# LSTM step of a two-layer recurrence: scan, tanh of c and h taken by halves of the units

### What does this kernel compute?

```python
def step(carry, xw_t):                       # LSTM, xw_t = x_t @ Wx + b
    prev_h, prev_c = carry
    a = xw_t + prev_h @ Wh
    i = sigmoid(a[:, :H]); f = sigmoid(a[:, H:2*H]); o = sigmoid(a[:, 2*H:3*H]); g = tanh(a[:, 3*H:])
    next_c = f * prev_c + i * g
    next_h = o * tanh(next_c)
...
def step(carry, wx_t):                       # spiking layer, wx_t = x_t @ W.T
    ut, st = carry
    ut = a * (ut - st) + (1.0 - a) * (wx_t + st @ Vz)
    st = (ut - 1.0 > 0)
...
x = x + lstm(x, cond_1024, ...)
x = x + spiking(x, cond_1024, ...)
```

### Which lines change?

The scan is two instructions of 6 elements, one for each half of the units, and each is followed by its own tanh of c and its own h; the second half's results of scan and tanh lie in the PSUM bank of g. PE's f product waits for each half of h by itself. Two waits are added that keep g's bank from being written while c_half still reads it.

```diff
@@ -116,12 +116,13 @@
 
         f_ps, i_ps, o_bank = bank("f_ps"), bank("i_ps"), bank("o_ps")
 
+
         pair_ps = ctx.enter_context(nc.psum_tensor("pair_ps", [128, 2, 512], F32))
         unit_ps, g_bank = pair_ps[:, 0], pair_ps[:, 1]
-        it_ps, c_tanh = unit_ps[:, 0:HB], unit_ps[:, 2 * HB:2 * HB + KB]
+        it_ps, c_tanh = unit_ps[:, 0:HB], pair_ps[:, :, 2 * HB:2 * HB + BATCH]
         ig_ps = pair_ps[:, :, 0:HB].rearrange("p n (k r) -> p n k r", r=C)
-        scan_flat = unit_ps[:, HB:HB + 3 * KB]
-        scan = scan_flat.rearrange("p (m s) -> p m s", s=3)
+        scan_flat = pair_ps[:, :, HB:HB + 3 * BATCH]
+        scan = scan_flat.rearrange("p k (b s) -> p k b s", s=3)[:, :, :, 2]
         g_ps, o_ps = (b[:, 0:HALVES * C].rearrange("p (k r) -> p k r", r=C)[:, :, 0:ROWS] for b in (g_bank, o_bank))
 
         rec_ps = bank("rec_ps")
@@ -137,8 +138,8 @@
 
             return s if s else STEPS
 
-        def h_of(slot):
-            return h_pad[:, slot, :, PAD:PAD + BATCH]
+        def h_of(slot, k=slice(0, HALVES)):
+            return h_pad[:, slot, k, PAD:PAD + BATCH]
 
         h_chunk = h_pad[:, 1:STEPS + 1, :, PAD:PAD + BATCH].rearrange("p s k b -> p k s b")
 
@@ -299,14 +300,20 @@
                 elif s == 0:
                     pe.wait_ge(signal, t0)
 
-            pe.wait_ge(h_ready, t + 1)
             gate_set(f_set, 1)
-            product(f_ps, ROWS, lambda k: h_left(slot, k, at), wh_sb, False, F).then_inc(f_summed, 1)
+
+            for k in range(HALVES):
+                pe.wait_ge(h_ready, HALVES * t + k + 1)
+                last = product(f_ps, ROWS, lambda k: h_left(slot, k, at), wh_sb, False, F, halves=(k,))
+            last.then_inc(f_summed, 1)
             gate_set(i_set, 2)
             product(i_ps, ROWS, lambda k: h_left(slot, k, at), wh_sb, False, I).then_inc(i_summed, 1)
             if first and s == 0:
                 pe.wait_ge(g_doubled, 2)
             gate_set(g_set, 4)
+            if s > 0:
+
+                pe.wait_ge(forget_parts, 2 * t + 1)
             product_unit(g_ps, lambda k: h_of(slot)[:, k, :], wh_sb, G, slice(at, at + BATCH)).then_inc(ig_parts, 1)
             gate_set(o_set, 3)
             product_unit(o_ps, lambda k: h_of(slot)[:, k, :], wh_sb, O, slice(at, at + BATCH)).then_inc(o_summed, 1)
@@ -355,8 +362,10 @@
                                            op0=ALU.add, op1=ALU.mult).then_inc(scan_parts, 1)
 
             dve.wait_ge(scan_parts, 2 * (t + 1))
-            nc.vector.tensor_tensor_scan(scan_flat, mul_line, add_line,
-                                         0.0, ALU.mult, ALU.add).then_inc(c_ready, 1)
+            for k in range(HALVES):
+                lanes = slice(3 * BATCH * k, 3 * BATCH * (k + 1))
+                nc.vector.tensor_tensor_scan(scan_flat[:, k, :], mul_line[:, lanes], add_line[:, lanes],
+                                             0.0, ALU.mult, ALU.add).then_inc(c_ready, 1)
 
         def dve_h(dve, s, t0, spiking):
             t = t0 + s
@@ -369,12 +378,13 @@
             if s == 3:
                 turn(o_next[:, :, :], yfo_ps).then_inc(o_turned, STEPS)
 
-            dve.wait_ge(h_parts, 2 * (t + 1))
-            nc.vector.scalar_tensor_tensor(out=h_of(s + 1), in0=gate_o, scalar=1.0, in1=by_half(c_tanh),
-                                           op0=ALU.add, op1=ALU.mult).then_inc(h_ready, 1)
+            for k in range(HALVES):
+                dve.wait_ge(h_parts, (HALVES + 1) * t + k + 2)
+                nc.vector.scalar_tensor_tensor(out=h_of(s + 1, k), in0=gate_o[:, k, :], scalar=1.0, in1=c_tanh[:, k, :],
+                                               op0=ALU.add, op1=ALU.mult).then_inc(h_ready, 1)
 
         def dve_c():
-            nc.vector.tensor_scalar(c_half[:, :], scan[:, :, 2], 0.5, None, ALU.mult).then_inc(forget_parts, 1)
+            nc.vector.tensor_scalar(by_half(c_half[:, :]), scan, 0.5, None, ALU.mult).then_inc(forget_parts, 1)
 
         def dve_prepare(dve, s):
 
@@ -438,15 +448,18 @@
                 act.wait_ge(o_summed, t + 1)
                 nc.scalar.activation(by_half(to[:, :]), o_ps[:, :, lo:hi],
                                      ACT.Tanh, scale=0.25).then_inc(h_parts, 1)
-                act.wait_ge(c_ready, t + 1)
-                nc.scalar.activation(c_tanh, scan[:, :, 2], ACT.Tanh, scale=0.5).then_inc(h_parts, 1)
+                for k in range(HALVES):
+                    act.wait_ge(c_ready, HALVES * t + k + 1)
+                    nc.scalar.activation(c_tanh[:, k, :], scan[:, k, :], ACT.Tanh, scale=0.5).then_inc(h_parts, 1)
 
             act.wait_ge(i_next_ready, t0 + STEPS)
             nc.scalar.activation(i_ps[:, 0:HB], i_next[:, :], ACT.Copy).then_inc(i_set, STEPS)
             act.wait_ge(g_next_ready, t0 + STEPS)
+
+            act.wait_ge(forget_parts, 2 * (t0 + STEPS) + 1)
             nc.scalar.activation(g_ps, g_next[:, :, 0:ROWS], ACT.Copy).then_inc(g_set, STEPS)
             act.wait_ge(o_next_ready, t0 + STEPS)
-            act.wait_ge(h_parts, 2 * (t0 + STEPS) - 1)
+            act.wait_ge(h_parts, (HALVES + 1) * (t0 + STEPS) - HALVES)
             nc.scalar.activation(o_ps, o_next[:, :, 0:ROWS], ACT.Copy).then_inc(o_set, STEPS)
 
 
@@ -492,7 +505,7 @@
                                     ALU.add).then_inc(ready, STEPS)
 
         def pool_chunk(pool, ending, more, t0, stored=None):
-            pool.wait_ge(h_ready, t0 + 1)
+            pool.wait_ge(h_ready, HALVES * (t0 + 1))
             pool.wait_ge(x_kept, t0)
             nc.gpsimd.tensor_tensor(by_step(y_new[:, :, :]), h_chunk, by_step(x_keep[:, :, :]),
                                     ALU.add).then_inc(y_ready, STEPS)
@@ -648,8 +661,8 @@
                 a_raw.unsqueeze(2).to_broadcast([128, HALVES, BATCH]), ALPHA_LO, ALPHA_HI,
                 ALU.max, ALU.min).then_inc(setup, 1)
             dve.wait_ge(setup, 9)
-            for signal in (h_ready, u_ready):
-                nc.vector.sem_inc(signal, 1)
+            nc.vector.sem_inc(h_ready, HALVES)
+            nc.vector.sem_inc(u_ready, 1)
 
             for n, (ps, gate) in enumerate(((f_ps, 0), (i_ps, 1))):
                 dve.wait_ge(first_seeded, n + 1)
```

### What did one profiled run look like?

The page is one execution under the profiler, slowest core; times in us unless marked ns, Lnnn a source line. Parts: engine busy times, 40 slices in busy tenths (PEclk is TensorE's granted clock), DMA queues, the critical chain, the costliest instruction groups (busy, mean ns, idle before and its releaser), DMA issues. The chain is left out here.

```text
span 1932.3 us, 312106 instructions
## 1 busy us (share of the span) xinstructions
PE 1866.8 (97%) x135565; PEld 1683.7 (87%) x135565; DVE 1654.2 (86%) x10006; ACT 934.6 (48%) x5636; POOL 957.4 (50%) x4368
## 2 busy tenths in 40 slices
PE   8999999999999999999999999999999999999998
PEld 6888888888888888888888888888888888888887
DVE  4888888888888888888888888888888888888887
ACT  2444444444444444444444444444444444444453
POOL 3454545455545454554545554545454545455544
PEclk7999999999999999999999999999999999999999
DMA  2000000000000000000000000000000000000000
GB/s 73 3 2 2 2 2 2 2 2 2 2 2 2 2 2 2 2 2 2 2 2 2 2 2 2 2 2 2 2 2 2 2 2 2 2 2 2 2 2 3
DMA packets 74895, 7.78 MB, mean 4 GB/s; under 512 B 73984, under 2 KB 74112, under 8 KB 74624
## 3 DMA queue, kind: packets, MB, share of 16 engines
q1 hardware_dynamic: 74736, 7.38, 2.8%
q10 hardware_dynamic: 144, 0.20, 0.0%
HBM read 5.45 MB, written 2.10 MB: 4 GB/s over the span
## 5 line engine op out<-in xcount | busy, mean ns | idle before, releaser
L225 PE MATMUL o_ps<-h_pad,wh_sb 128*32 128x2 f32 x32768 | 483.7, 174 | 0.0
L215 PE MATMUL rec_ps<-v_sb,spikes 128*2 128x64 f32 x16400 | 466.4, 219 | 5.8 <-DVE spikes L331 3.8
L215 PE MATMUL f_ps<-wh_sb,h_pad 128*8 128x64 f32 x16384 | 423.0, 220 | 49.8 <-DVE h_pad L373 47.1
L225 PE MATMUL pair_ps<-h_pad,wh_sb 128*32 128x2 f32 x32768 | 465.4, 172 | 0.0
L225 PEld LDWEIGHTS pair_ps<-h_pad,wh_sb 128*32 128x32 f32 x32768 | 431.1, 111 | 0.0
L429 ACT ACTIVATE tf<-rec_ps 128x4 f32<-128x4 f32 x1024 | 177.8, 174 | 510.7 <-DVE rec_ps L337 510.7
L215 PE MATMUL i_ps<-wh_sb,h_pad 128*8 128x64 f32 x16384 | 419.7, 219 | 2.8 <-issue 2.8
L225 PEld LDWEIGHTS o_ps<-h_pad,wh_sb 128*32 128x32 f32 x32768 | 398.2, 108 | 0.0
L215 PEld LDWEIGHTS f_ps<-wh_sb,h_pad 128*8 128x8 f32 x16384 | 238.5, 89 | 131.6 <-DVE h_pad L373 105.3
L215 PEld LDWEIGHTS rec_ps<-v_sb,spikes 128*2 128x2 f32 x16400 | 248.9, 83 | 72.9 <-DVE spikes L331 5.0
L465 POOL TENSOR_TENSOR drive<-decay,wy 128x4 f32<-128x4 f32 x1024 | 208.0, 203 | 169.3 <-DVE wy L317 73.6
(11 more groups left out here) (77 smaller groups left out, 2470.6 us busy)
## 6 DMA issues: line engine op xcount, KB each, us to landing
x_load<-x SPq DMA_DIRECT2D x257, 8.0 KB, 1.6
out<-out_unit SPq DMA_DIRECT2D x256, 8.0 KB, 1.4
wx_sb<-wx SPq DMA_DIRECT2D x1, 1024.0 KB, 4.9
wh_sb<-wh SPq DMA_DIRECT2D x1, 1024.0 KB, 7.0
eye_sb<-eye SPq DMA_DIRECT2D x1, 256.0 KB, 3.2
v_sb<-v SPq DMA_DIRECT2D x1, 256.0 KB, 3.5
noteye_sb<-noteye SPq DMA_DIRECT2D x1, 256.0 KB, 4.0
wt_sb<-wt SPq DMA_DIRECT2D x1, 256.0 KB, 5.7
```

Source lines behind the costliest of these rows:

```text
L215: last = nc.tensor.matmul(ps[C * j:C * j + rows, 0:HB], left(k), w[:, k, lo:lo + HB], start=start and k == 0, stop=k == HALVES - 1, skip_g ...
L225: last = nc.tensor.matmul(ps[C * j:C * (j + 1), m, cols], w[:, k, lo:lo + C], right(k), start=start and m == 0 and k == 0, stop=k == HALVE ...
```

### How fast was the old version?

| what | value |
|---|---|
| time, median of 3 runs (lowest to highest) | 1935.38 us (1935.29 to 1937.73) |
| profiled execution: its time, its span | 1934.12 us, 1932.3 us |
| PE busy (matmul) | 1866.8 us, 97% |
| PE weight loads busy | 1683.7 us, 87% |
| DVE busy | 1654.2 us, 86% |
| ACT busy | 934.6 us, 48% |
| POOL busy | 957.4 us, 50% |
| granted PE clock, mean | 0.993 |

### What happened to the run time?

Change in run time: +3.2%.

| kernel | median us | lowest to highest | runs |
|---|---|---|---|
| before | 1935.34 | 1935.12 to 1937.73 | 4 |
| changed | 1997.38 | 1996.46 to 1997.81 | 4 |

The ratio is 1.0317, 95% interval 1.0302 to 1.0332: 62.0 us slower, 0.061 us a step. The profiled execution took 1997.66 us, its span was 1995.8 us.

The account below looks back on a forecast made before the run. The prediction took DVE's chain from h to the turn of f to set each 1.84 us step; 0.07 us later less 0.015 for smaller operations, by 1024 steps, adds 56 us, giving 1992 us, range 1955 to 2025.

Parts of the forecast that it names:

- the two paths are level and either one sets the step: From h to the turn of f, through PE's f product or through DVE's instructions, both paths take 0.70 us.
- PE only gains idle time: PE can begin f a few hundredths of a us earlier, but DVE's later chain sets the step, so nothing is gained.
- the sum: Per step: plus 0.07 us for the later second half of h, less perhaps 0.015 for smaller operations, is 0.055 us.
- one cost assumed in every step: The later second half of h delays DVE's instructions behind it by 0.055 us a step, 56 us in 1024 steps.

### Why was the prediction right in its time and wrong in its cause?

**The outcome.** The changed kernel took 1997.38 us, against a kernel before of 1935.34; predicted were 1992 in 1955 to 2025. The prediction put the whole loss down to a second h that comes late and delays the DVE instructions behind it in every step. The main cause is another: the second scan, which delays the transposes of the next chunk's data and, behind them, PE's f product in two of four steps, together with the added waits for g's PSUM bank in a third. Adding to the kernel before only an idle second scan cost 27.3 us, only the two waits 14.4 us, only an idle second h 2.2 us, and all three together 51.6, beside the 62.0 us of the change.

**The step that failed: "the two paths are level and either one sets the step".** The prediction took the path through DVE (h, turn of rec, c_half, u, spikes, turn of f) to have no slack, from two readings: 0.70 us from h to the turn of f on both paths in one step, and 9.6 us of idle time in 1024 steps before the turn of f. The step it measured was not a typical one: there the turn of rec started 0.11 us after h, while the median of three of the four kinds of step was 0.076 to 0.087. And the idle time before the turn of f counts from the end of the spikes instruction, whose duration of 0.17 us covers the wait; started back to back, the turn can follow 0.10 us after spikes' start, and it followed after 0.14 in two of the four kinds of step. Further down, tanh of f and the addition had another 0.03 us to wait for i's side. With an idle second h alone the turn of rec came 0.066 us later and the next scan 0.001; the idle time stayed 9.6 us. So an added h instruction cost nearly nothing, and a late h costs only what exceeds about 0.07 us of slack, where the prediction had 0.055 us in every step.

**"PE only gains idle time".** Right in two steps of four, wrong in the other two. The four steps of a chunk are numbered 0 to 3. In steps 0 and 3 f started 0.017 and 0.015 us earlier than in the kernel before (0.614 us after the scan instead of 0.631 and 0.629), and another path came last. In steps 1 and 2 f did not start early but late, 0.686 and 0.683 us after the scan instead of 0.63, and the steps took 1.902 and 1.892 us instead of 1.84. In the kernel before the turn of i started 0.70 us after f in each step and the scan 0.51 after that, so there the start of f sets the step. With only an idle second scan added and h in time, f started at 0.69 and the same two steps took 1.90. The path through PE has little to spare in the changed kernel too: with f held until both halves of h were there, it took 2028.58 us, 31 us more.

**What was not in the sum.** What stands behind the scan on DVE. The prediction priced a small instruction at 0.07 to 0.10 us of DVE (0.07 for an idle scan, 0.09 for the real second one), but charged it to the second half of h alone. In steps 1 and 2 the same slot delays the turn of wy and of the next g, for which PE waits with a product that stands ahead of f; that is the 27.3 us. Also not in it: the waits that the diff adds, which hold the copy of g once in four steps from 0.46 to 0.96 us after the scan. That is the 14.4 us.

**What held.** The second half of h starts 0.095 us later than h did (predicted 0.07), and in step 0, where neither of the other costs acts, the chain behind it does set the step: 0.023 us longer, as 0.095 less the slack of about 0.07. In step 1 it comes last too, by 0.007 us, so there either delay would have lengthened the step. In step 3 it makes c_half, and so g's bank, 0.03 later. Added up from these medians, an estimate, the late second half stands for 0.06 us a chunk, 16 us in 256, of a loss of 0.216 us a chunk; no run isolates it.

**Why the time came out.** By luck: one cost assumed in every step, 56 us, stood for several costs in different steps, 62 us, which were 0.023, 0.060, 0.048 and 0.085 us in the four steps of a chunk. The chance given to slower, 0.83, rested on a mechanism that accounts for the smaller part of the loss.

### What carries over to other kernels?

Slack in a chain of short instructions is read from start to start, against the smallest interval that the same pair shows elsewhere, not from the idle time between them, because a duration hides the wait; take it over many steps, and for each kind of step if a loop has several. When an instruction is added, ask what stands behind it on its engine in every step, and what another engine's program order puts behind that. An idle copy of the added instruction in the old kernel prices each slot alone, for one run. The prices need not add up exactly: here the three alone gave 44 us and together 51.6.

### What did the runs show of the hardware?

Two small DVE instructions cost DVE far less than their durations. An idle second h of 128x2, added to the kernel before, has a duration of 0.150 us but the next instruction starts 0.066 us later; for an idle second scan of 6 elements it is 0.15 us and 0.07. The Trainium skill ("Perfetto Trace Analysis", section "Optimizing Scalar/DVE Operations") says that a profiled duration is about twice the engine's busy time, the second half overlapping the next instruction; these two agree. Longer instructions of the same trace do not come down as far: the turn of rec (128x64) has a duration of 0.243 us, and c_half, which has nothing to wait for, starts 0.17 us after it.

Halving the elements saved next to nothing: the scan 0.177 us for 6 instead of 0.192 for 12, tanh 0.157 for 2 a partition instead of 0.158 for 4, h 0.156 instead of 0.159.
